# A two-layer graph network: the gather stages in short aligned loops, and the index copies and projection evacuations moved from VectorE to ScalarE

## The edit

In the second stage ScalarE makes all index copies, into a tile for four supertiles, and evacuates every projection; VectorE did both in part. VectorE's and ScalarE's loops there go by four supertiles (VectorE's was unrolled over 48 with an If at each sort step; ScalarE's outer loop still goes by two relation pairs), TensorE's by one relation pair where it was two. The sort goes one step after each supertile. Several loops of VectorE, ScalarE and TensorE now start at an address that is a multiple of 256 instructions. Evacuation slots go by (block - 1) mod 4, with the fifth kept for block 0. VectorE splits off a relation's low weight part at the start of the relation before it, not after its second supertile.

```diff
+        def loop(eng, first, end):
+            eng.addr_align(256)
+            return eng.Fori(first, end)
+        def place(q, b):
+            return (GS, q) if b == 0 else ((b - 1) % GS, QQ * q + (b - 1) // GS)
-        gslot = sb("gslot", [P, 2 * GS, J], I32)
+        gslot = sb("gslot", [P, GS, J], I32)
...
+        def forward_quads(eng, i, u):
+            with loop(eng, 0, QQ) as r:
+                yield r, GS + 2 * QS * i + QS * u + GS * r, 2 * QQ * i + QQ * u + r + 1
...
+            def take_rows(k, s, n, rnd):
+                for h in (n, n + 1):
+                    if past(rnd, 1):
+                        act.wait_ge(s_gath[k][h], 16 * J * rnd)
+                    elif k == 2:
+                        act.wait_ge(s_gath[1][h], 16 * J * (ST // GS))
+                nc.scalar.copy(gslot[:, n:n + 2, :].rearrange("p a j -> p (a j)"),
+                               (row_src if k == 1 else row_dst)[:, bass.ds(J * s, 2 * J)]).then_inc(s_rows[k], 1)
...
+            def backward_relations(i, last=False):
+                for u in range(2):
+                    q = 2 * i + NQ // 2 + u
+                    if not (last and u):
+                        weights_high(q + 1, 1 - u, i + NQ // 4 + u)
+                    evacuate(act, nc.scalar.copy, q, 0, place(q, 0))
+                    for r, s, t in forward_quads(act, i, u):
+                        for n in range(GS):
+                            evacuate(act, nc.scalar.copy, q, GS * r + 1 + n, quad_place(q, r, n))
+                            if n % 2 == 1 and not (last and u):
+                                take_rows(1, s + GS + n - 1, n - 1, t + 1)
+                            elif n % 2 == 1:
+                                with act.If(r < QQ - 1):
+                                    take_rows(1, bounded_to(act, s + GS + n - 1, ST - 2), n - 1, t + 1)
...
-            with act.Fori(1, ST // GS) as i:
+            with loop(act, 1, ST // GS) as i:      # backward gathers' index copies
...
-            with pe.Fori(0, NQ // 4) as i:
-                for u in range(2):
-                    q = 2 * i + NQ // 2 + u
-                    pe.wait_ge(s_wlo, q + 1)
-                    project(q, u, 0, 1)
-                    for m in range(QS):
-                        project(q, u, m + 1, 1)
...
+            with loop(pe, 0, NQ // 2) as i:
+                q = i + NQ // 2
+                pe.wait_ge(s_wlo, q + 1)
+                u = pe.snap(nc.s_assert_within(q & 1, 0, 1))
+                project(q, u, 0, place(q, 0), 1)
+                for m in range(QS):
+                    project(q, u, m + 1, place(q, m + 1), 1)
+                    if m % GS == 0:
+                        w = windows_of(pe, 0, QS * i + GS + m, GS)
+                    sum_projections(1, QS * i + GS + m, m % GS, QQ * i + 1 + m // GS, w[m % GS])
...
-            with dve.Fori(0, NQ // 4) as i:
-                with dve.If(i > NQ // 4 - 2):
-                    order_by_source()
-                for u in range(2):
-                    for m in range(QS):
-                        s = 2 * QS * i + GS + QS * u + m
-                        if m % 2 == 1:
-                            with dve.If(i < 2):
-                                sort_region(i, u, m // 2)
-                        one_hot(1, s, m % 2, dst_f, w[m % GS + 1])
-                        add_sums(1, s - 1, 1 - m % 2, dst_f, AW, w[m % GS])
-                        if m % 2 == 0 and not (u == 1 and m >= QS - GS):
-                            take_rows(1, s + GS, m % (2 * GS))
-                        if (m + 1) % 5 % 2 == 1:
-                            evacuate(dve, nc.vector.tensor_copy, q, m + 1)
...
+            def forward_sums(i, u, sorting=False, last=False):
+                if not last:
+                    weights_low(2 * i + NQ // 2 + u + 1, 1 - u)
+                for r, s, t in forward_quads(dve, i, u):
+                    w = windows_of(dve, 0, s - 1, GS + 1)
+                    for n in range(GS):
+                        one_hot(1, s + n, n % 2, dst_f, w[n + 1])
+                        add_sums(1, s + n - 1, 1 - n % 2, dst_f, AW, w[n])
+                        if sorting:
+                            sort_second(2 * QQ * i + QQ * u + r, n, last=(n == GS - 1))
...
-            with dve.Fori(1, ST // GS - 1) as i:
+            with loop(dve, 1, ST // GS - 1) as i:  # backward quads
```

More of the change, by code:

```diff
@@ L34 @@
 S2 = SI // 4 + 1
-T2 = T1 + 2 * SI + 4
 RG = 4
@@ L41 @@
 QS = 24
+QQ = QS // GS
+T2 = T1 + (2 * GS + 1) * QQ * (NQ // 4) + 5
 assert ST == GS + QS * NQ // 2 and QS % GS == 0 and QS == NB - 1
@@ L198, in gnn_program @@
         s_plan = sem("s_plan")
-        s_rows = sem("s_rows")
+        s_rows = [None] + [sem(f"s_rows{k}") for k in (1, 2)]
         s_gath = [[sem(f"s_gath{k}_{h}") for h in range(GS if k else 2)] for k in range(3)]
@@ L220, in gnn_program @@
         s_done = [None] + [sem(f"s_done{k}") for k in (1, 2)]
-        s_rows2 = sem("s_rows2")
         s_xagg = [sem(f"s_xagg{k}") for k in range(3)]
@@ L239, in past, with quad_place, evacuate @@
             return not isinstance(s, int) or s >= n
-        def evacuate(eng, copy, q, b):
-            n = b % 5
+        def loop(eng, first, end):
[3 more added lines that the diff above has]
+            return (GS, q) if b == 0 else ((b - 1) % GS, QQ * q + (b - 1) // GS)
+        def quad_place(q, r, n):
+            return n, QQ * q + r
+        def evacuate(eng, copy, q, b, at):
+            n, use = at
             eng.wait_ge(s_proj, NB * q + b + 1)
[L245 to L248, removed]
+            if past(use, 1):
+                eng.wait_ge(s_pst[n], 16 * use)
             copy(pstage[n].rearrange("p r f -> p (r f)"), pslots[n]).then_inc(s_pev[n], 1)
@@ L265, in windows_of, with bounded_to @@
             return [(bounded(eng, w & 31), bounded(eng, (w >> 5) & 31), (w >> 10) & 0x3FFF) for w in words]
+        def bounded_to(eng, v, most):
+            return v if isinstance(v, int) else eng.snap(nc.s_assert_within(
+                v, 0, most, skip_runtime_bounds_check_because="an If sees to the last"))
         def bounded(eng, v):
@@ L317, in store_projections @@
                 for b in range(NB):
-                    n = b % 5
-                    sp.wait_ge(s_pev[n], 5 * q + b // 5 + 1)
+                    n, use = place(q, b)
+                    sp.wait_ge(s_pev[n], use + 1)
                     sp.dma_start(pv[d][bass.ds(q - d * (NQ // 2), 1), :, b, :, :].rearrange("q p r f -> (q p) r f"),
@@ L357, in _ @@
             for n in range(5):
-                sp.wait_ge(s_pst[n], 16 * 5 * NQ)
+                sp.wait_ge(s_pst[n], 16 * NQ * (1 if n == GS else QQ))
             for b in range(0, NB - 1, OB):
@@ L402, in _ @@
                 for n in range(5):
-                    pool.wait_ge(s_pst[n], 16 * 5 * (NQ // 2) * k)
-                for s, n, rnd, at in (eights(pool) if k == 1 else ((s, n, rnd, n) for s, n, rnd in quads(pool))):
+                    pool.wait_ge(s_pst[n], 16 * (NQ // 2) * k * (1 if n == GS else QQ))
+                for s, n, rnd in quads(pool):
                     if past(s, GS):
@@ L408, in _ @@
                         pool.wait_ge(s_done[1], ST)
-                    pool.wait_ge(s_rows if k == 1 else s_rows2, GS // 2 * rnd + n // 2 + 1)
+                    pool.wait_ge(s_rows[k], GS // 2 * rnd + n // 2 + 1)
                     pool.sem_inc(s_go, 1)
@@ L412, in _ @@
                         pool.indirect_dma_start(gbuf[:, n, j, 0:H], None, proj[k - 1][:, :],
-                                                bass.IndirectOffsetOnAxis(ap=gslot[:, at, j:j + 1], axis=0)
+                                                bass.IndirectOffsetOnAxis(ap=gslot[:, n, j:j + 1], axis=0)
                                                 ).then_inc(s_gath[k][n], 16)
@@ L528, in _, with forward_relations @@
             transposed_high(NB - 1)
-            def relations(i, next_i, every=False):
+            def take_rows(k, s, n, rnd):
[6 more added lines that the diff above has]
+                               (row_src if k == 1 else row_dst)[:, bass.ds(J * s, 2 * J)]).then_inc(s_rows[k], 1)
+            def forward_relations(i):
                 for u in range(2):
-                    if next_i is True or u == 0:
-                        weights_high(2 * i + u + 1, 1 - u, i + u)
+                    weights_high(2 * i + u + 1, 1 - u, i + u)
                     for b in range(NB):
-                        if every or b % 5 % 2 == 0:
-                            evacuate(act, nc.scalar.copy, 2 * i + u, b)
+                        evacuate(act, nc.scalar.copy, 2 * i + u, b, place(2 * i + u, b))
+            def backward_relations(i, last=False):
[12 more added lines that the diff above has]
+                                    take_rows(1, bounded_to(act, s + GS + n - 1, ST - 2), n - 1, t + 1)
             def weights_high(q, par, half):
@@ L546, in _ @@
             weights_high(0, 0, 0)
[L547 to L562, removed]
```

(61 more changed lines are left out.)

## What the kernel has to compute

```python
def _typed_pass(feat, W, bias, src_idx, dst_idx, etypes, norm_per_edge, n):
    proj = jnp.einsum('ni,rio->rno', feat, W)
    m = proj[etypes, src_idx] + bias
    m = m * norm_per_edge[:, None]
    return segment_sum(m, dst_idx, num_segments=n)
m_forward  = _typed_pass(feat, Wf, forward_bias,  src, dst, etypes, norm_f, n)   # norm_f = 1/in-degree
m_backward = _typed_pass(feat, Wb, backward_bias, dst, src, etypes, norm_b, n)   # norm_b = 1/out-degree
s = feat @ loop_weight
return s + s + self_bias + m_forward + m_backward
```

## The kernel as it stood

| | |
|---|---|
| time, median of three | 3948.47 us (3942.91 to 3949.34) |
| profiled execution, its time / its span | 3943.39 us / 3941.6 us |
| PE, PEld busy | 84%, 73% |
| DVE, ACT, POOL busy | 67%, 26%, 59% |
| granted TensorE clock, mean | 0.96 |
| first gather of the second stage starts at | 1881.35 us |

### Its profile

How to read it: one execution, slowest core, us unless ns; L and a number is a source line. 1 busy time by engine, 2 the same in 40 slices (tenths; PEclk the granted TensorE clock), 3 DMA queues, 4 the chain that set the end, 5 groups by cost and what they waited for, 6 DMA issues and landing times.

```text
span 3941.6 us, 70214 instructions
## 1 busy us (share of the span) xinstructions
PE 3314.1 (84%) x18784; PEld 2864.0 (73%) x18785; DVE 2648.5 (67%) x3870; ACT 1031.7 (26%) x1671; POOL 2309.1 (59%) x2362
## 2 busy tenths in 40 slices
PE   6999999999999993899677777878867777787776
PEld 5999999999999993688455556656645666665654
DVE  6999999999999997777566765334354444444444
ACT  3555555555555553344000000000010000000000
POOL 1555555555555550000677676777777777777775
PEclk8999999999999996999898999999989999999999
DMA  5666666666666650466455556555533333333333
GB/s 178 185 187 186 186 185 183 185 182 183 182 183 176 184 175 14 145 208 209 149 161 155 151 154 160 168 157 161 162 110 105 105 100 100 99 104 105 105 105 114
DMA packets 325878, 595.62 MB, mean 151 GB/s; under 512 B 77030, under 2 KB 196436, under 8 KB 325716
## 3 DMA queue, kind: packets, MB, share of 16 engines
q0 software_dynamic: 137984, 411.19, 36.3%
q1 hardware_dynamic: 185868, 180.03, 14.1%
q10 hardware_dynamic: 1864, 2.52, 0.2%
HBM read 478.12 MB, written 115.41 MB: 151 GB/s over the span
## 4 chain that ended last, share of the span: by engine, by line
PE 68%; DVE 12%; issue 10%; POOL 4%; DMA 3%; DVEq 3%; ACT 1%; POOLq 0%; SPq 0%; ACTq 0%
PE pc L648 13%; PE pa L657 12%; PE pa L696 7%; PE pu L696 4%; PE pg L623 4%; PE pu L630 4%; PE pu L634 4%; PE pu L759 4%; POOL fa L412 4%; PE pg L759 4%; PE pg L696 3%; DVE tops L1154 3%; PE pc L643 2%; DMA fa<-proj,gslot 2%; DVE key L1157 2%
## 5 line engine op out<-in xcount | busy, mean ns | idle before, releaser
L412 POOL DMA_INDIRECT fa<-proj,gslot x1568 | 1499.1, 956 | 943.8 <-issue 436.0
L395 POOL DMA_INDIRECT fa<-ptab,slot x784 | 806.1, 1028 | 639.6 <-issue 325.2
L657 PE MATMUL pa<-fa,onehot 128*128 128x258 f32 x1760 | 467.0, 413 | 236.9 <-DVE onehot L964 154.3
L648 PEld LDWEIGHTS pc<-ws,hr 128*128 128x128 f32 x4704 | 608.9, 189 | 17.7
L648 PE MATMUL pc<-ws,hr 128*128 128x256 f32 x4704 | 616.0, 280 | 0.0
L964 DVE SCALAR_TENSOR_TENSOR fa<-pc,base,src_f 128x512 f32<-128x512 f32 x406 | 303.8, 751 | 447.7 <-PE pa L696 325.4
L657 PEld LDWEIGHTS pa<-fa,onehot 128*128 128x128 f32 x1760 | 347.4, 203 | 343.7 <-issue 290.1
L696 PE MATMUL pa<-fa 128*128 128x258 f32 x1568 | 373.4, 380 | 0.0
L696 PEld LDWEIGHTS pa<-fa 128*128 128x128 f32 x1568 | 297.2, 190 | 44.8
L696 PE MATMUL pu<-fa 128*128 128x258 f32 x784 | 199.6, 398 | 120.2 <-DVE acc L1021 74.0
L485 ACT CAST hr<-fa 128x1024 fp32r<-128x1024 f32 x196 | 206.4, 1053 | 308.3 <-DVE fa L970 302.6
(11 more groups left out here) (147 smaller groups left out, 5052.7 us busy)
## 6 DMA issues: line engine op xcount, KB each, us to landing
proj<-fa SPq DMA_DIRECT2D x400, 256.0 KB, 2.4
fa<-in_ea_t SPq DMA_DIRECT2D x392, 128.0 KB
fa<-proj,gslot POOLq DMA_INDIRECT x1568, 2.7
fa<-ptab,slot POOLq DMA_INDIRECT x784
fa<-in_Wrel SPq DMA_DIRECT2D x32, 256.0 KB, 3.0
ptab<-fa SPq DMA_DIRECT2D x25, 256.0 KB, 2.0
out<-res SPq DMA_DIRECT2D x4, 768.0 KB
res<-in_x SPq DMA_DIRECT2D x1, 1792.0 KB, 20.2
```

What stands on the lines that cost most here:

```text
L395: pool.indirect_dma_start(pbuf[:, n % 2, j, :], None, ptab[:, :], bass.IndirectOffsetOnAxis(ap=slot[:, n, j:j + 1], axis=0)).then_inc(s_ga ...
L412: pool.indirect_dma_start(gbuf[:, n, j, 0:H], None, proj[k - 1][:, :], bass.IndirectOffsetOnAxis(ap=gslot[:, at, j:j + 1], axis=0)).then_i ...
L648: last = nc.tensor.matmul(pc[:, j, :], uT[:, par, a, kk, j * P:(j + 1) * P], w2s[:, c, kk, :], start=False, stop=(j == jj + 1 and n == 2 a ...
L657: last = nc.tensor.matmul(pa[:, bank, 0:width], keys[:, at, j, :], rows[:, j, :], start=(n == 0), stop=(n == len(todo) - 1))
```

## On the chip

The kernel needs nearly the same time, 0.41% more.

The changed kernel takes 3961.38 us (median of 8 executions, 3955.86 to 3965.28) where the kernel before takes 3944.44 us (median of 8, 3938.75 to 3949.94): a ratio of 1.0041, with a 95% interval of 1.003 to 1.0052. It is 17 us slower. The prediction was 3920 us, range 3892 to 3950.

A forecast was written before the change was run, and what follows sets the result against it. GpSimd's issue of indirect DMAs was taken to bound both gather stages. 3948 us, less 28 forward and 5 backward, plus 5 charged for new waits, gave about 3920 us, range 3892 to 3950.

The forecast's parts named there:

- What bounds the stage: Both gather stages: GpSimd's issue of indirect DMAs, one each 1.25 us, about 980 us for a stage's 784 gathers.
- What the relief of VectorE brings: Forward stage: VectorE loses evacuations and index copies and has its sort spread evenly, winning back 25 to 30 us.
- some 45 us of stops: Forward stage: GpSimd's loss above normal gaps: 25 us on buffer release, 6 us on index copies, 15 us in issue.
- the 15 us of gaps with no releaser: GpSimd's issue gaps, counted to the forward stage: 15 us above the normal gap, single ones to 7.0 us.
- The reading of VectorE's long stops: Forward stage, before one-hots: stops of up to 8.0 us with no releaser look like fetches of the long unrolled body.
- The alignment: Backward stage, where 157 gathers in 200 us leave about 17 us: aligned loops may return 5 us.
- all that is new at relation borders: Forward stage: VectorE behind the high weights, index copies behind evacuations, more TensorE jumps back; charged 5 us.
- the slack that four gather buffers give: Forward stage: four buffers give about 10 us, which should hide most of the new waits.
- The way to the other side that was named: Forward stage: late index copies stop GpSimd 3 us in each of 48 quads, about 4065 us; chance of slower 0.11.

## Afterwards

### Why the prediction was wrong

In the forward stage GpSimd gathers the rows of each supertile (512 edges) by indirect DMA, VectorE makes a one-hot matrix, TensorE multiplies the two, and at the border between two of the eight relation pairs new weights are loaded and split. The forecast was 3920 us where the kernel before takes 3944 us; measured were 3961 us.

The measured outcome is a loss of 17 us, made of three parts: aligning the short loops of the forward stage costs 34 to 41 us, the 64-byte shift of the tiles 6 to 13 us by the ratios, in the untouched first layer (10.9 us there in the trace), and the rest of the change wins about 29 us. The main cause is the alignment.

- **What bounds the stage: right.** GpSimd issues an indirect DMA each 1.25 us where nothing holds it, before and after the change (81 in 100 us). Only its stops can be won.

- **What the relief of VectorE brings: right, in size too.** The prediction took back 25 to 30 us of some 45 us of stops. With 64 unused bytes behind the smaller index tile, so that the other tiles lie as before, and without the alignment of the short loops, the forward stage takes 998.7 us where the kernel before takes 1027.9: 29 us won. That kernel, at 3916.8 us against 3947.0 (ratio 0.9922), is close to the 3920 us that were forecast. The change itself was not that kernel, and the near number is in part luck: the stops were over-counted. Of the 15 us of gaps with no releaser, the largest, 7.0 us, stands before the first backward gather (at 2909.24 us) and is no loss of the forward stage. By the gaps in the timelines, less 0.3 us for each, GpSimd lost 36 us there in the kernel before, 43 in the changed kernel, and 7 with the alignment out; so 29 of 36 us were won, not 25 to 30 of 45. The reading of VectorE's long stops held: behind the turn of its loop over 48 supertiles, in the kernel before, it executed nothing for 4.2, 6.1 and 3.1 us.

- **The alignment: this is the step that failed.** The prediction credited it with 5 us in the backward stage and gave it no price in the forward stage; all that is new at relation borders was charged with 5 us together. It is the main cause of the lost gain. With the alignment of VectorE's and ScalarE's loops over four supertiles taken out and nothing else changed, the forward stage fell from 1035.1 to 998.7 us and the kernel from 3957.2 to 3916.8 us. The space up to the next boundary is filled with instructions that the engine executes on every entry, since these loops lie inside the loop over relation pairs and are entered eight times on each engine. The trace with the alignment executes 2463 more instructions, all of them fills. The trace's record of instructions holds each of them with its time:

```
engine, relation pair   fills executed, first to last   gap before the loop's first work
VectorE, 1st and 3rd    217 in 10.5 us                  11.61, 11.49 us
VectorE, 2nd and 4th     88 in  4.1 us                   5.16,  5.13 us
VectorE, 5th             76 in  3.5 us                   4.44 us
VectorE, 6th            121 in  5.7 us                   6.51 us
VectorE, 7th            113 in  5.3 us                   6.17 us
VectorE, 8th            122 in  5.7 us                   8.48 us
ScalarE, 1st, 3rd, 5th   84 in  3.3 us                   3.38, 2.60, 2.59 us
ScalarE, 2nd, 4th, 6th  227 in  9.2 us                   8.48, 8.48, 8.50 us
ScalarE, 7th            227 in  9.2 us                   9.13 us
ScalarE, 8th            232 in  9.4 us                   9.32 us
```

  One fill took 47 ns on VectorE and 39 to 40 ns on ScalarE. The 16 entries execute 2434 of them; the other 29 stand in front of the backward loops, whose fills change with the length of the code ahead. On VectorE the fills begin beside the split of the weights (1.2 us), and behind them the engine still reads from a table which node blocks the supertiles touch (1.2 us at the seventh pair); at the eighth there is no split to run beside and the read took 1.8 us, so its gap is the longest for its fills. Loading instructions is not what took the time: within a run of fills one fill followed the other in under 60 ns, but for a single step of 0.3 us on ScalarE or 0.4 us on VectorE in the runs of over 150.

- **Why such gaps reach the end.** VectorE's border is a series: wait for ScalarE's high weights (up to 8.1 us), split (1.2 us), fill (up to 10.5 us), then the first one-hot, for which TensorE waited 13.5 us at the border at supertile 148, where the granted clock then stood at 1.2 GHz for 14 us and its next eight products took 3.8 instead of 1.9 us; ScalarE's border is a load of the weights (5 to 6 us) and its own fill, ahead of the next index copy. Together they pass the slack that four gather buffers give, which the prediction put at about 10 us. The wait for the weights alone does not: with the loops written out or unaligned VectorE still waited 33 us in 7 times for the weights and GpSimd's longest wait for it was 0.8 to 1.1 us. The fill alone still does, by half: with the fill kept but the low weights made behind the last supertile, the stage came to 1017.2 us, 18 us above the 998.7 us without the fill and 18 us below the 1035.1 us with both. What the lower clock adds to this is not separated: it is granted for 125 us of the forward stage with the alignment and for 77 us without, and at the border at supertile 148 it fell while TensorE waited.

- **Why the alignment brought nothing to set against this.** Inside the aligned loops the gaps without a releaser before one-hots are no shorter: the changed kernel has 111.1 us of them in 36 times, of which the eight entries are 59.0, so 52.1 us in 28 others, 1.9 us each; with the alignment out there are 58.6 us in 38, 1.5 us each. The Trainium skill, "Advanced Engine Details and Errata", section "ISA Cache", gives the sequencers of all engines but TensorE two cache lines of 256 instructions. VectorE's loop over four supertiles with the sort is 182 instructions in the program as built. By that rule it fits into two lines wherever it starts, so a boundary would spare it nothing. The trace agrees as far as it goes: unaligned, no gap without a releaser before a one-hot is over 2.5 us. The number of lines and their length were not tested; the only stops at a loop's turn are at longer bodies (VectorE's loop over 48 supertiles, in both kernels: 4.2, 6.1 and 3.1 us before, 4.4 us after). In the backward stage, whose loops stayed aligned in every variant of the changed kernel, the gathers took 1005.7 to 1010.3 us, in the kernel before and its moved variants 1005.3 to 1010.0 us: the predicted 5 us did not come.

- **The way to the other side that was named: the wrong one.** A late index copy in each of 48 groups of four supertiles was feared. In the changed kernel GpSimd's excess over the normal gap on index copies was 17 us, in six places, all behind borders; with the alignment out it was 4 us.

- **The first layer: not seen at all.** The prediction took what it did not touch as unchanged. But the smaller index tile moved every tile behind it by 64 bytes, the large buffer of the first layer's stationary operands from byte 159040 of a partition to 158976, a multiple of 256. In the traces a group of twelve 128x128 by 128x256 products then takes 1.60 instead of 1.57 us; 392 groups make 12 us, and TensorE is busy for over 99% of the stage, so its end came 10.9 us later. Shown from both sides: the changed kernel with 64 unused bytes behind the tile had 1.57 us and lost only 1 us there; the kernel before with 192 unused bytes, which gives the same starts modulo 256, had 1.60 us, a first layer of 1509.9 us and a ratio of 1.0029. In all ten profiles the three slow starts gave 1507.8 to 1509.9 us, the other seven 1495.7 to 1499.2. Starts at 128 modulo 256 gave 1.58 us and no change of time (1.0004 with this buffer alone, 0.9997 with all tiles moved), since these groups took 4 to 6 us more in all and the layer's other products 2 to 5 us less. Which of the moved tiles does it is not separated: all three (the one-hots and the two large buffers) were moved together in the two slow cases. By the ratios the effect on the whole time is 6 us (changed kernel, with and without the 64 bytes), 13 us (the same two without the alignment) and 11 us (kernel before, with and without the 192 bytes), each with an interval of 5 to 7 us either way. Why the start matters is not known; VectorE and ScalarE took no longer there (VectorE's subtraction of the high part was even 13 ns shorter, 1227 instead of 1240).

### What to carry to other kernels

Aligning a loop is free only where the code ahead of it is passed once: before an inner loop the fill is executed at each entry, here up to 217 instructions and 10.5 us on VectorE and 232 and 9.4 us on ScalarE, so compare the executed instruction counts of the two pages first. A stop of an engine off the critical path must be added to the stops in series with it before it is held against the buffers' slack. Cut the window of a wait at the stage's border, or a gap of the next stage is counted in it. And when an untouched stage gets slower, look at where the tiles lie: a tile that shrinks moves all behind it, and a padding tile in the old kernel tests that alone.

### What the runs showed of the hardware that was not expected

- An alignment filling instruction took 47 ns on VectorE (113 in 5.28 us), 39 to 40 ns on ScalarE (84 in 3.27 us, 227 in 9.16 us), and 72 ns on TensorE (102 in 7.4 us).
- VectorE executes the fills while its instruction of before still runs: at the seventh pair they began at 2672.00 us, with the split of the weights that lasted from 2671.99 to 2673.21 us.
- The same TensorE products took 1.57, 1.58 or 1.60 us for twelve, by whether the buffers started at 64, 128 or 0 modulo 256 bytes, at a granted clock of 1.00 (2.4 GHz) from 100 to 1490 us. In a stage where TensorE is busy for over 99% that was worth 11 us of 1500.
- VectorE's and ScalarE's loops over four supertiles, unaligned, ran as fast as the same code written out six times (998.7 and 999.2 us).
